# One half tile's first-block output, and its residual sum, moved one chunk later on ScalarE and VectorE

## The edit

`first_out` of the second half tile (index 1) is no longer issued right behind that of the first. On ScalarE it stands behind the tanh of chunk 5, on VectorE behind `silu` and `act` of chunk 5. The small instruction that joins the two greatest values, `x_max_own`, goes with it. TensorE, GpSimd and the DMA queues have the program that they had.

```diff
@@ ScalarE
                     extra = {FIRST_WITH: [lambda: hidden(n)],
-                             FIRST_WITH + 1: [lambda: first_out(n, 0), lambda: first_out(n, 1)],
+                             FIRST_WITH + 1: [lambda: first_out(n, 0)],
+                             FIRST_WITH + 2: [lambda: first_out(n, 1)],
                              6: [lambda: x_hi(n, 0), lambda: x_hi(n, 1)],
                              10: [lambda: t_hi(n)]}
@@ VectorE
-                    extra = {FIRST_WITH + 1: [lambda: first_out(n, 0), lambda: first_out(n, 1), lambda: x_max_own(n)],
+                    extra = {FIRST_WITH + 1: [lambda: first_out(n, 0)],
+                             FIRST_WITH + 2: [lambda: first_out(n, 1), lambda: x_max_own(n)],
                              6: [lambda: x_scale(n), lambda: x_lo(n, 0), lambda: x_lo(n, 1), lambda: x_unscale(n)],
                              9: [lambda: lora_t(n)]}
```

## The program it belongs to

```python
def first_block(x, session, channels, seq_len):       # x: (128, 32, 512), one 32x512 matrix a batch
    h = einsum('bct,bch->bht', x * channel_mask, W_sess[session]) + b_sess[session]
    h = gelu(h)
    out = einsum('bht,hs->bst', h, W2) + b2
    return out * (arange(512) < seq_len)              # mask along time

def second_block(x, lora):                            # rows of 512, 32 rows a batch
    gate = x @ W_gate.T + lora_gate(x)                # width 1376
    up   = x @ W_up.T   + lora_up(x)
    act  = silu(gate) * up
    return act @ W_down.T + lora_down(act)

x = x + first_block(x, ...)
x = x + second_block(x, ...)
```

## Baseline

| | value |
| --- | --- |
| median of the runs | 1002.44 us |
| the profiled execution | 1001.37 us |
| its span, first to last instruction | 999.5 us |
| TensorE (PE) busy | 936.8 us, 94% |
| VectorE (DVE) busy | 546.0 us, 55% |
| ScalarE (ACT) busy | 291.4 us, 29% |
| GpSimd (POOL) busy | 244.7 us, 24% |
| mean granted TensorE clock | 0.996 of full speed |

### Its profile

How to read it: one execution, slowest core, us unless ns; L and a number is a source line. 1 busy time by engine, 2 the same in 40 slices (tenths; PEclk the granted TensorE clock), 3 DMA queues, 4 the chain that set the end, 5 groups by cost and what they waited for, 6 DMA issues and landing times.

```text
span 999.5 us, 21735 instructions
## 1 busy us (share of the span) xinstructions
PE 936.8 (94%) x8600; PEld 708.5 (71%) x8600; DVE 546.0 (55%) x1227; ACT 291.4 (29%) x513; POOL 244.7 (24%) x480
## 2 busy tenths in 40 slices
PE   2786889999999999999999999999999999999998
PEld 2554765868778686868677786868687786868694
DVE  5877673646556372636455472736465463736443
ACT  3754551313222231223232231213232232313111
POOL 1220025032321414041322414140323214140010
PEclk9999999999999999999999999999999999999999
DMA  9850423021111323131210313030221213131000
GB/s 209 325 169 1 156 69 115 22 93 44 59 56 25 112 25 112 22 109 28 79 43 19 111 25 112 22 114 23 82 54 32 84 25 112 25 111 23 24 11 22
DMA packets 61984, 72.58 MB, mean 73 GB/s; under 512 B 39729, under 2 KB 43002, under 8 KB 61882
## 3 DMA queue, kind: packets, MB, share of 16 engines
q1 hardware_dynamic: 54186, 42.86, 15.1%
q0 software_dynamic: 7168, 28.32, 8.6%
q10 hardware_dynamic: 528, 0.00, 0.0%
HBM read 50.98 MB, written 11.80 MB: 63 GB/s over the span
## 4 chain that ended last, share of the span: by engine, by line
PE 79%; DVE 11%; ACT 4%; issue 3%; DMA 1%; POOL 0%; SPq 0%; ACTq 0%; DVEq 0%; POOLq 0%
PE gu_ps L1313 37%; PE d_ps L1335 23%; PE gu_ps L1325 6%; DVE ob_buf L990 2%; DVE x L994 2%; ACT ob_buf L743 2%; PE o_ps L1369 2%; PE h_ps L1268 2%; PE h_ps L1258 1%; PE d_ps L1340 1%; PE h_ps L1284 1%; DVE x_max L996 1%; DVE sq_own L930 1%; PE o_ps L1370 1%; DVE act L1066 1%
## 5 line engine op out<-in xcount | busy, mean ns | idle before, releaser
L1313 PE MATMUL gu_ps<-xT,w_gu 128*128 128x256 f16 x4224 | 491.4, 273 | 7.9 <-DVE act L1066 7.5
L1313 PEld LDWEIGHTS gu_ps<-xT,w_gu 128*128 128x128 f16 x4224 | 406.5, 98 | 82.7 <-issue 23.1
L1335 PE MATMUL d_ps<-dn,act_t 128*128 128x512 f16 x1056 | 238.4, 379 | 2.0 <-DVE dn L982 2.0
L764 ACT ACTIVATE th<-gu_ps,u_gu 128x256 f32<-128x256 f32 x176 | 81.4, 471 | 411.8 <-PE gu_ps L1325 410.2
L1335 PEld LDWEIGHTS d_ps<-dn,act_t 128*128 128x128 f16 x1056 | 101.5, 98 | 116.3 <-ACT dn L689 2.2
L1063 DVE SCALAR_TENSOR_TENSOR silu<-th,gu_ps 128x256 f32<-128x256 f32 x176 | 73.3, 417 | 189.1 <-ACT th L764 189.1
L1325 PE MATMUL gu_ps<-tT,b_gu 128*128 128x128 f16 x1408 | 107.3, 219 | 2.7 <-DMA b_gu<-b_up_tab,idx 1.8
L1325 PEld LDWEIGHTS gu_ps<-tT,b_gu 128*128 128x128 f16 x1408 | 93.2, 98 | 7.1 <-issue 3.1
L1066 DVE SCALAR_TENSOR_TENSOR act<-gu_ps,u_gu,silu 128x256 f32<-128x256 f32 x176 | 85.2, 484 | 6.2
L1104 DVE SCALAR_TENSOR_TENSOR o_tile<-d_ps,a_exp,x 128x512 f32<-128x512 f32 x32 | 24.0, 751 | 102.3 <-PE d_ps L1340 102.3
L1053 DVE TENSOR_REDUCE a_max<-act 128x1 f32<-128x256 f32 x176 | 73.2, 416 | 3.8
(11 more groups left out here) (196 smaller groups left out, 917.0 us busy)
## 6 DMA issues: line engine op xcount, KB each, us to landing
x<-in_x SPq DMA_DIRECT2D x32, 256.0 KB, 4.3
out<-o_tile SPq DMA_DIRECT2D x32, 256.0 KB, 2.7
b_up_tab<-bg_out SPq DMA_DIRECT2D x8, 352.0 KB, 3.0
wgu_st<-in_L_cond_W_down SPq DMA_DIRECT2D x2, 1376.0 KB, 7.2
wgu_st<-in_L_cond_W_gate SPq DMA_DIRECT2D x1, 2560.0 KB
wgu_st<-in_L_cond_W_up SPq DMA_DIRECT2D x1, 2560.0 KB, 11.9
dn<-in_L_cond_A_down SPq DMA_DIRECT2D x1, 1376.0 KB, 6.2
w_gu<-in_L_cond_B_gate SPq DMA_DIRECT2D x2, 640.0 KB
```

Source lines behind the costliest of these rows:

```text
L764: nc.scalar.activation(th[:, (t.par + c) % 2, :], gu_ps[(t.par + c) % 2][:, 0, :], ACT.Tanh, scale=u_gu[t.par][:, 0:1].bitcast(F32)).then_ ...
L1313: nc.tensor.matmul(bank[:, g, :], w_gu[:, h, i, columns(g)], xT[t.par][:, j, h, :], start=g + h + k == 0, stop=False)
L1335: nc.tensor.matmul(d_ps[s][:, :], act_t[:, i, c, s * P:(s + 1) * P], w_dn[:, c, j, :], start=first and k == 0, stop=False)
```

## Forecast, written ahead of the run

TensorE, 94% busy, was taken as the bound. Removing 0.5 us waits, less a new wait of about 0.1 us, nets 0.35 to 0.4 us in 14 tiles, about 5.3 us: 997.1 us, 994.8 to 1000.2 for 8 in 10.

## On the chip

The edit hardly moved the run time (-0.41%).

The kernel with the change takes 999.78 us (median of 22 runs, 996.45 to 1002.48); the kernel before, run beside it, takes 1003.22 us (22 runs, 1000.44 to 1007.47). The ratio is 0.9959, with a 95% interval of 0.9948 to 0.997: 4.1 us faster, between 3.0 and 5.2. Gains and losses that stand beside a ratio are worked out from the ratio; the two medians themselves lie 3.4 us apart. Of the 22 runs of the kernel before, 5 stand apart from the rest at 1006.4 to 1007.5 us, none of the kernel after does, and no profile was taken of such a run, so a profile shows where time goes and the ratio how much it is.

What follows compares the result with a forecast made beforehand.

Steps and rivals of the forecast that it cites:

- The whole wait goes: Ahead of chunk 7's gate-up product: TensorE's fourteen waits for chunk 5's activation vanish, about 0.53 us each, 7.5 us in all.
- The later scale of the next x is mostly hidden: Behind chunk 6's activation: the greatest value comes about 1.5 us later, but the scale ends only about 0.3 us later.
- chunk 9 gets a new wait of about 0.1 us: Chunk 9's product: act of chunk 7 would end near 914.85, wanted near 914.78, so TensorE waits about 0.1 us.
- The transposed x comes just in time: Ahead of the transposed x's first use: transposing traffic would end near 917.8, against a first use at 917.85.
- The path to a slower kernel: Before the LoRA product: later greatest value passed on whole, 1.2 us wait, 14 times 0.7 us, about 1012 us; slower 0.06.
- 0.35 to 0.4 us net in each of 14 tiles, 5.3 us: TensorE's net gain per tile after the new wait at chunk 9, about 5.3 us over 14 tiles, giving 997.1 us.
- nothing is added: VectorE's order: no work added; 2.63 us of its work trades places with about 1.4 us of chunk 5's work.

## Afterwards

### Why the prediction was right, and what it left out

The main cause of the gain: in the 14 tiles behind the first that prepare a next one, VectorE no longer runs 2.1 us of other work between chunk 5's tanh and its silu, so TensorE finds the bank of chunk 7 free. The 14 waits, 7.5 us in all, are gone after the change, and all behind the first tile takes 5.6 us less (mean of the profiles with the new order there against those with the old). With the move undone in those tiles alone, the waits are back (7.4 us) and the kernel is 1.8 us slower than before. With VectorE's part of the move alone, ScalarE left as it was, the waits are gone too.

- **The whole wait goes.** Right. Silu of chunk 5 starts right behind its tanh, and the products of chunks 6 and 7 step at 3.07 us instead of 3.73. What is given back is thus 0.66 us a tile, more than the 0.50 to 0.53 us of the named wait. A misreading beside it changes no sum: the moved work was put at 2.63 us, but its last 0.32 us or so is the greatest value of the chunk before, which kept its place; the moved work itself takes 2.31 us (905.52 to 907.83).
- **The later scale of the next x is mostly hidden, and chunk 9 gets a new wait of about 0.1 us.** Right in kind: in tile 14 `act` of chunk 7 ends at 913.50 and the product starts at 913.56, 0.16 us behind the undisturbed step. The scale itself came later by less than the 0.3 us expected: behind the start of chunk 6's product the transposes are issued after 7.24 us there, against 7.09 before.
- **The transposed x comes just in time.** Right on the whole. TensorE waits for it in four tiles, 1.6 us in all, 0.7 at most. The path to a slower kernel, in which the whole delay of the scale is passed on, did not come: it priced a wait of 1.2 us in every tile.
- **0.35 to 0.4 us net in each of 14 tiles, 5.3 us.** Right for these tiles: 5.6 us measured, 0.40 each. That the net came out so well is partly luck. The step gave back 0.66 and not 0.5 us, while chunk 9 (0.16 us) and the waits for the transposed x (1.6 us in 14 tiles, 0.11 each) took more than the 0.1 us it allowed for; 0.66 less 0.27 is 0.39.
- **The sum ended there.** This step failed. It took the moved work as free in every tile ("nothing is added") and left the first tile out. There VectorE also makes the second parts of the weights, and TensorE's next weight transposes wait for these. Put ahead of the weight parts of chunk 5, the moved work lengthens TensorE's wait behind chunk 5 from 1.41 to 3.73 us and takes 2.5 off the wait behind chunk 4, so the two waits alone cost nothing (8.03 against 8.20 us). But TensorE then spends more time at 1.2 GHz: chunk 5's product takes 5.28 instead of 4.12 us, and the first half tile's down product 6.59 instead of 4.91, 2.8 us in all, with a granted clock of 0.90 instead of 1.00 from 140 to 160 us. With the move in the first tile alone the kernel took 1005.08 us against 1003.4 before, 1.8 us slower by the ratio (0.3 to 3.3). With the move everywhere, but in the first tile behind the weight parts, that wait was 1.79 us, the down product took 4.91 us and the ratio to before was 0.9942 (0.9919 to 0.9965).

By the runs the two terms make the result: 5.6 us less 1.8 is 3.8, and the change measured 4.1 (3.0 to 5.2). The profiles alone give less, since they put the first tile's loss at 2.8 us in two executions laid side by side and at 4.1 on average (163.7 against 159.6 us); the size of that loss is known to a microsecond or two only. So the forecast of 5.3 us was on the right side and in its range, near its upper end (999.78 of at most 1000.2 us), and too high by the first tile. The forecast 997.1 us lies 2.7 us below the median of 999.78; of that 0.8 is the kernel before itself, which ran at 1003.22 us beside the change and not at 1002.44.

What stays open: why the low clock falls where it does. The wait just ahead of the low stretch near 137 us is the same in both orders (1.73 us, for VectorE's `tm`, a step of the LoRA path), and the one ahead of the down product too (1.96 us). The runs show that the stretches come with the moved work ahead of the weight parts (four profiles of four) and not otherwise (none of four); they do not show by what way.

### What to carry to other kernels

An engine that runs in program order and serves two consumers is a place where the order itself costs time: look for an engine that the profile shows far from full (VectorE is busy for 55% here) but that stands between a finished producer and the bottleneck's next wait. Move the work that nobody waits for behind the work that somebody waits for, and then check how far the chain of the moved work still has to its own consumer. Do this for each kind of pass through the loop: here the first pass, in which the same engine also prepares weights, lost by the move (the kernel was 1.8 us slower with it there alone), while the 14 others gained 5.6 us.

### What the runs showed of the hardware

- TensorE's granted clock differs between executions of one kernel at one place: chunk 4's product in the first tile took 2.78 us in one profile of the kernel before, at a granted clock of 1.00 (89.3 to 91 us), and 4.45 in the other, at 0.55. The two executions took 1001.37 and 1002.63 us. The Trainium skill, in "TensorE: Matmul & The Clock Gate", Part 1: The HAM clock gate, calls the slow start of a kernel "run-variable". The traces show such a difference too (2.78 against 4.45 us), here not at the start but at 89 us, inside the first tile.
- The wait that the profile names is not the whole loss. Before the change the profile names 0.50 us idle ahead of chunk 7's product in tile 14, but the step from the start of chunk 6's product to that of chunk 7's was 3.73 us against an undisturbed 3.07, a loss of 0.66.
- More busy time can mean lost time: PE's busy time rose by 7.7 us (936.8 to 944.5) at the same 8600 matmuls while the kernel became faster. Nearly all of it, 7.2 us, lies in the stretch up to the first LoRA product (109.2 and 116.4 us busy, at a mean granted clock of 0.98 and 0.94); behind it TensorE is busy for 827.3 and 827.7 us. Work at 1.2 GHz is what lengthens it, as in the down product of the first half tile (6.59 us for the matmuls that took 4.91).
